# A graph layer with a routed expert block: routing in three ranges, slots scattered by indirect DMA

**Trace summary.** How to read it: one execution, slowest core, us unless ns; L and a number is a source line. 1 busy time by engine, 2 the same in 40 slices (tenths; PEclk the granted TensorE clock), 3 DMA queues, 4 the chain that set the end, 5 groups by cost and what they waited for, 6 DMA issues and landing times.

```text
span 1177.2 us, 24695 instructions
## 1 busy us (share of the span) xinstructions
PE 1100.6 (93%) x6450; PEld 948.7 (81%) x6451; DVE 404.3 (34%) x1171; ACT 534.9 (45%) x1560; POOL 492.0 (42%) x579
## 2 busy tenths in 40 slices
PE   7999799999748859999999999999999999999996
PEld 5668677555435559999999999999999999999995
DVE  4563794788458911111111111111111111111111
ACT  2656441346709934444444444444444444444441
POOL 2565777672200023444434444334443344433432
PEclk9999989999958979999999999999999999999998
DMA  8323213355700067787777777777777777777772
GB/s 269 111 87 91 57 49 129 123 163 187 271 24 1 1 205 215 218 229 227 225 224 214 228 229 225 225 216 222 231 225 225 220 218 228 228 226 222 214 214 45
DMA packets 145328, 210.73 MB, mean 179 GB/s; under 512 B 72784, under 2 KB 125264, under 8 KB 130704
## 3 DMA queue, kind: packets, MB, share of 16 engines
q1 hardware_dynamic: 119968, 175.20, 47.7%
q0 software_dynamic: 24080, 35.07, 13.1%
q10 hardware_dynamic: 1248, 0.08, 0.1%
HBM read 162.54 MB, written 47.77 MB: 179 GB/s over the span
## 4 chain that ended last, share of the span: by engine, by line
PE 85%; DVE 6%; POOL 2%; issue 2%; DMA 2%; ACT 1%; POOLq 0%; SPq 0%; ACTq 0%; DVEq 0%
PE bank L1324 32%; PE bank L1335 31%; PE bank L1101 12%; PE bank L1222 4%; PE bank L1308 2%; PE bank L1233 2%; POOL RING L396 1%; POOL RING L399 1%; PE bank L1096 1%; DVE X L1021 1%; DVE X L1020 1%; DMA al_table<-KX 1%; DMA RING<-x_table,GM 0%; DVE RING L810 0%; ACT X L618 0%
## 5 line engine op out<-in xcount | busy, mean ns | idle before, releaser
L655 ACT ACTIVATE HGT<-bank,GM 128x128 f32<-128x128 f32 x840 | 228.7, 384 | 409.4 <-PE bank L1324 409.4
L1335 PE MATMUL bank<-KX,HGT 128*128 x1680 | 379.8, 379 | 0.0
L1335 PEld LDWEIGHTS bank<-KX,HGT 128*128 128x128 f32 x1680 | 311.3, 190 | 38.0
L452 POOL DMA_INDIRECT rows_out<-RING,GM x105 | 167.4, 1595 | 353.5 <-DMA rows_out<-RING,GM 181.7
L1049 DVE TENSOR_TENSOR RING<-bank,X 128x256 f32<-128x256 f32 x105 | 44.6, 424 | 501.7 <-issue 410.2
L1324 PEld LDWEIGHTS bank<-RING,GM 128*128 128x128 f32 x1696 | 199.7, 194 | 4.1 <-ACT RING L646 1.4
L1324 PE MATMUL bank<-RING,GM 128*128 128x128 f32 x1696 | 200.1, 277 | 1.0 <-ACT RING L646 1.0
L1324 PEld LDWEIGHTS bank<-RING,KX 128*128 128x128 f32 x1664 | 193.9, 192 | 3.9 <-ACT RING L646 1.3
L1324 PE MATMUL bank<-RING,KX 128*128 128x128 f32 x1664 | 194.3, 275 | 1.0 <-ACT RING L646 1.0
L437 POOL DMA_INDIRECT RING<-x_table,GM x105 | 105.9, 1008 | 84.9 <-POOL GM L434 83.2
L434 POOL COPY GM<-X 128x1 int32 (+1 forms) x105 | 76.7, 730 | 102.8 <-DVE X L1039 93.2
(11 more groups left out here) (219 smaller groups left out, 1016.6 us busy)
## 6 DMA issues: line engine op xcount, KB each, us to landing
KX<-w_in SPq DMA_DIRECT2D x60, 1024.0 KB, 5.2
GM<-w_in SPq DMA_DIRECT2D x53, 1024.0 KB, 5.1
regroup<-RING SPq DMA_DIRECT2D x103, 128.0 KB, 5.4
RING<-regroup SPq DMA_DIRECT2D x103, 128.0 KB, 4.8
xt_table<-KX SPq DMA_DIRECT2D x7, 1036.0 KB, 4.6
X<-x_in SPq DMA_DIRECT2D x6, 896.0 KB, 11.1
rows_out<-X SPq DMA_DIRECT2D x7, 512.0 KB, 3.9
x_table<-KX SPq DMA_DIRECT2D x7, 512.0 KB, 3.2
```

The lines of the kernel that those rows point to most:

```text
L452: nc.gpsimd.indirect_dma_start(out=out, out_offset=bass.IndirectOffsetOnAxis(ap=idx[:, 2 + u:3 + u], axis=0), in_=yw[:, u, :], in_offset=N ...
L655: last = nc.scalar.activation(hidT[:, u, c * P:(c + 1) * P], bank[4 + 2 * u + c // HC][:, ds(c % HC * P, P)], ACT.Gelu, bias=b1_sb[:, ds(e ...
L1335: mm = nc.tensor.matmul(bank[1 + u][:, 0:C], hidT[:, u, c * P:(c + 1) * P], w2_all[:, ds(e * (2 * HC * C) + c * C, C)], start=(c == 0), st ...
```

**Timings so far.**

| what | value |
|---|---|
| median of 3 runs | 1178.02 us (1177.61 to 1178.45) |
| the profiled execution | 1178.98 us, span 1177.2 us |
| PE busy | 1100.6 us (93%) |
| DVE, ACT, POOL busy | 404.3, 534.9, 492.0 us |
| granted PE clock, mean | 0.967 |
| chain that ended last | PE 85%, DVE 6%, POOL 2%, DMA 2% |
| DMA | 210.73 MB, 179 GB/s over the span |

**Computes.**

```python
xt = layernorm(x)                                  # (6250, 256)
logits = xt @ Wr + br                              # 8 experts
top_p, top_idx = top_k(softmax(logits), 2)
weights = top_p / top_p.sum(-1)
xn = (xt - mean) * rsqrt(var + 1e-5)
xe = xn[None] * ln_g[:, None] + ln_b[:, None]      # by expert
h = gelu(einsum('end,edh->enh', xe, W1) + b1)      # hidden width 1024
y = einsum('enh,ehd->end', h, W2) + b2
out = x + (weights * y[top_idx]).sum()
```

**Modification.** The 49 token tiles are routed in three ranges (tiles 0 to 10, 11 to 24, 25 to 48). The first two ranges are chosen and placed inside the second pass, after its units 7 and 10; the third between the first expert tiles. The place of each token is computed as an address in a DRAM table `slots`, one column per (expert, tile of 128), and written there by 98 indirect DMAs of 128 rows of 8 bytes (token, weight); 22 of them stand in GpSimd's program before the expert tiles. Three lists name expert tiles: 14 that the first range fills, 28 that are full by the second, 63 for the rest; each reads its token numbers and weights from a copy of the table in SBUF that is loaded once per list. The one-hot operands, the 98 table matmuls and their helpers on ACT and DVE are gone. W1's second buffer moves, and the first two tiles go through the same regrouping in DRAM as the others. The number of expert tiles stays 105.

```diff
+RANGES = [(0, 11), (11, 25), (25, NT)]
+LISTS = [14, 28, FT - 42]
+LAT = [0, 14, 42, FT]
+COLS = NE * NT + 1
...
+        PLACED = {7: 0, 10: 1}
...
 # SyncE
+                if u == NU + 1:
+                    for t in range(2):
+                        store(t, t, 0)
+                        load(t, t, 0)
...
 # GpSimd
+            def scatter(first, last):
+                for j in range(first, last):
+                    t, k = j // 2, j % 2
...
+                    nc.gpsimd.indirect_dma_start(out=slots[:, :], out_offset=bass.IndirectOffsetOnAxis(ap=slot_i[:, t, k:k + 1], axis=0),
+                                                 in_=pay[:, t, k, :], in_offset=None).then_inc(s_scat, 16)
+            def load_slots(r):
+                pool.wait_ge(s_scat, 32 * RANGES[r][1])
+                nc.gpsimd.dma_start(tab[r], by_part).then_inc(l_tab[r], 16)
+            AHEAD = [(7, 0), (8, 4), (9, 9), (10, 14), (11, 20), (11, 22)]
...
+            def tile_of(t):
+                return pool.value_load(tc[0:1, ds(t, 1)], min_val=0, max_val=2 * COLS - 2)
-                nc.gpsimd.tensor_copy(idx[:, u:u + 1], gidx[:, ds(t, 1)]).then_inc(f_gi, 1)
+                nc.gpsimd.tensor_copy(idx[:, u:u + 1], tab_i[r][:, ds(tile_of(t), 1)]).then_inc(f_gi, 1)
...
+            for t in range(6, LAT[2] + 6):
+                enter(t)
+                gather(t, t % 2, t // 2, list_of(t))
                 add(t - 6, t % 2)
+                where(t - 5, 1 - t % 2, list_of(t - 5))
+                r = 1 if done < 2 * RANGES[1][1] else 2
+                more = min(2 * RANGES[r][1] - done, 3 if r == 1 else 2)
...
+                    scatter(done, done + more)
...
 # VectorE, in the second pass
+                if u in PLACED:
+                    place(PLACED[u])
+                    tiles(PLACED[u])
+                if u + 1 in PLACED:
+                    choose(PLACED[u + 1])
...
 # VectorE, at the first expert tiles
+            turn(0, 0, 0)
+            turn(1, 1, 0)
+            choose(2)
+            turn(2, 0, 1)
+            turn(3, 1, 1)
+            dve.wait_ge(l_tab[0], 16)
+            result(0, 0, 0)
+            turn(4, 0, 2)
+            place(2)
+            result(1, 1, 0)
+            turn(5, 1, 2)
+            tiles(2)
...
 # TensorE: gone
-            for s in range(2 * NT):
-                b = s % 4
...
-                nc.tensor.matmul(table, ohb[:, b, :], rv[:, b, :], start=False, stop=False).then_inc(t_mm, 1)
 # TensorE: new
+            def counted(r):
...
+                nc.tensor.matmul(at[:, 0:n * NE], ones, of(incl), start=True, stop=False)
+                if r:
+                    nc.tensor.matmul(at[:, 0:n * NE], ones, carry.unsqueeze(2).to_broadcast([P, NE, n]), start=False, stop=False)
+                nc.tensor.matmul(at[:, 0:n * NE], below, of(choE), start=False, stop=True)
...
+            hidden(0, 0, 0)
+            hidden(1, 0, 1)
...
+            pe.wait_ge(s_list, 1)
             second(0, 0)
+            counted(2)
```

More of the change, by code:

```diff
@@ L30 @@
 RR = (1 + EPS) ** -0.5
+RANGES = [(0, 11), (11, 25), (25, NT)]
+LISTS = [14, 28, FT - 42]
+LAT = [0, 14, 42, FT]
+COLS = NE * NT + 1
+assert all(128 * k <= 2 * P * b - NE * (P - 1) + P - 1 for k, (_, b) in zip(LAT[1:3], RANGES))
 def gps_layer(nc, x, edges, wk, wqT, wv, wgnn, attn, wproj, bproj, vecs, wg1, bg1, wg2,
@@ L77, in gps_layer @@
         logits = kall[:, 5632:5632 + NT * NE]
-        upper, cols = kall[:, 6024:6152], kall[:, 6152:6280]
-        tok = kall[:, 6280:6280 + 16 * NT].rearrange("p (j t) -> p j t", t=NT)
+        below, desc, br_sb = kall[:, 6024:6152], kall[:, 6152:6160], kall[:, 6160:6168]
+        pay = kall[:, 6168:6364].rearrange("p (t k c) -> p t k c", k=2, c=2)
+        slot_i = kall[:, 6364:6462].bitcast(i32).rearrange("p (t k) -> p t k", k=2)
+        valid, junk_at = kall[:, 6462:6463], kall[:, 6463:6464]
+        blank = kall[:, 6464:6464 + 2 * (COLS // 3)]
+        ones = kall[:, 6726:6854]
+        te, tc = (kall[0:1, 6854 + j * FT:6854 + (j + 1) * FT].bitcast(i32) for j in range(2))
+        used = kall[0:1, 7064:7073]
+        jj, junk_2 = kall[0:1, 8380:8443], kall[:, 8443:8444]
+        resets = [HGS[:, :, :].rearrange("p u c -> p (u c)")[:, NE * a:NE * b] for a, b in RANGES]
         c2 = kall[:, 7100:7612].rearrange("p (f c) -> p f c", f=NK)
@@ L116, in gps_layer @@
         xq = RING[:, 2304:2304 + 2 * C].rearrange("p (u c) -> p u c", u=2)
-        w1_tile = (GM[:, :, :].rearrange("p t c -> p (t c)")[:, 0:2048], kall[:, 0:2048])
+        w1_tile = (GM[:, :, :].rearrange("p t c -> p (t c)")[:, 0:2048], X[:, 5400:5400 + NK * HID])
         hidT = HGT[:, 0:4, :].rearrange("p g c -> p (g c)").rearrange("p (u c) -> p u c", u=2)
[L121 to L142, removed]
+        xat = [0]
+        def xtake(n):
+            xat[0] += n
+            return X[:, xat[0] - n:xat[0]]
+        NR = max(b - a for a, b in RANGES)
+        work, oh, choE, incl = xtake(NE * NR), [xtake(NE * NR) for _ in range(2)], xtake(NE * NR), xtake(NE * NR)
@@ new lines, in gps_layer @@
+        posb = xtake(NE * NR + NE)
+        mx, dd, sp_, lof, hif, fi = (xtake(2 * NR).rearrange("p (k t) -> p k t", k=2) for _ in range(6))
+        pi, lo, hi = (xtake(2 * NR).bitcast(i32).rearrange("p (k t) -> p k t", k=2) for _ in range(3))
+        df, ex, den = xtake(NR), xtake(NR), xtake(NR)
+        carry = xtake(NE)
+        cnt_i, full_i = (xtake(NE)[0:1, :].bitcast(i32) for _ in range(2))
+        full, upto_, delta, spare = (xtake(NE)[0:1, :] for _ in range(4))
+        JM = max(LISTS)
@@ L143, in gps_layer @@
+        ge, gd = (xtake(JM * NE)[0:1, :] for _ in range(2))
+        ev, cv = (xtake(JM)[0:1, :] for _ in range(2))
+        assert xat[0] <= RANGES[0][1] * XE
+        TABAT = 3000
+        tab = [X[:, TABAT + 2 * COLS * j:TABAT + 2 * COLS * (j + 1)] for j in range(3)]
+        tab_i = [a.bitcast(i32) for a in tab]
+        W1B = 5400
+        b2_all = X[:, W1B + NK * HID:W1B + NK * HID + NE * C]
         gm = GM[:, :, :].rearrange("p t c -> p (t c)")
-        flng_sb, flnb_sb, b1_sb, br_sb = gm[:, 2048:2064], gm[:, 2064:2080], gm[:, 2080:2144], gm[:, 2144:2152]
@@ L145, in gps_layer @@
[L145 to L146 removed]
+        flng_sb, flnb_sb, b1_sb = gm[:, 2048:2064], gm[:, 2064:2080], gm[:, 2080:2144]
         idx = gm[:, 2196:2200].bitcast(i32)
[L148 removed]
+        half = sb("half", [P, 1])
         bank = [ctx.enter_context(nc.psum_tensor(f"bank{b}", [P, 512], fp32)) for b in range(8)]
@@ L214, in gps_layer, with stored, pairs @@
         SCALED = [0, 0, 0, 0, 1, 2, 3, 4, 5, 7, 9, 10, 11, 12, 13, 14]
+        PLACED = {7: 0, 10: 1}
+        def stored(b, j):
+            return 16 * len([v for v in range(NU) if UNITS[v][0] < b and v % 2 == j])
+        def pairs(engine, a, b, step):
+            with engine.Fori(a // 2, b // 2) as i:
+                step(2 * i, 0, i)
+                step(2 * i + 1, 1, i)
         @block.sync
@@ L245, in _, with fetch_w1, store, load @@
             load_w2(1)
+            def fetch_w1(t, u):
+                if not (isinstance(t, int) and t < 2):
+                    sp.wait_ge(f_h, t - 1)
+                e = sp.value_load(te[0:1, ds(t, 1)], min_val=0, max_val=NE - 1)
+                sp.dma_start(w1_tile[u], w1[:, ds(e * (NK * HID), NK * HID)]).then_inc(f_w1[u], 16)
+            def store(t, u, h):
+                sp.wait_ge(f_gat[u], 16 * h + 16)
+                if not (isinstance(t, int) and t < 2):
+                    sp.sem_inc(s_held, 1)
+                    sp.wait_ge(f_ld[u], 16 * h)
+                    sp.sem_inc(s_held, 1)
+                sp.dma_start(by_row[u].rearrange("j p c -> p j c"), xs[:, u, :].rearrange("p (j c) -> p j c", j=4)
+                             ).then_inc(f_st[u], 16)
+            def load(t, u, h):
+                sp.wait_ge(f_st[u], 16 * h + 16)
+                if not (isinstance(t, int) and t < 2):
+                    sp.sem_inc(s_held, 1)
+                    sp.wait_ge(f_x, t - 1)
+                    sp.sem_inc(s_held, 1)
+                sp.dma_start(xr[:, u, :], by_chunk[u]).then_inc(f_ld[u], 16)
             done_w2 = 2
@@ L269, in _ @@
                     sp.dma_start(x4_t[:, a:b, :], xf[:, v % 2, 0:b - a, :]).then_inc(b_xfd[v % 2], 16)
[L270 to L295, removed]
             def step_w(s, u, h):
@@ L309, in _ @@
             step_w(1, 1, 0)
-            with sp.Fori(1, (FT - 4) // 2) as i:
-                step_w(2 * i, 0, i)
-                step_w(2 * i + 1, 1, i)
+            pairs(sp, 2, LAT[1] - 2, step_w)
+            sp.wait_ge(s_list, 2)
+            pairs(sp, LAT[1] - 2, LAT[2] - 2, step_w)
+            sp.wait_ge(s_list, 3)
+            pairs(sp, LAT[2] - 2, FT - 5, step_w)
             step_w(FT - 5, 0, (FT - 5) // 2)
@@ L316, in _ @@
             fetch_w1(FT - 1, 0)
[L318 removed]
+            sp.wait_ge(s_dummy, 16 * 5)
             sp.wait_ge(f_add, 16 * FT)
@@ L384, in _ @@
                     inverse_spreads2(BEFORE_GATHER[b])
```

(224 more changed lines are left out.)

318 lines of the change are left out of this document (149 added, 169 removed).

**Forecast.** PE was taken to bound the second pass and the expert tiles, but not the gap between: 1178 - 93 (earlier start) + 8 (pass stretch) + 8 (third range's chains) + 7 (scatters) = 1108 us, range 1088 to 1138.

**Effect.** The kernel now needs 5.1% less time.

| what | before | after |
|---|---|---|
| median | 1177.9 us (1177.61 to 1178.45, 4 runs) | 1118.33 us (1117.7 to 1118.98, 4 runs) |
| ratio, 95% interval | | 0.9494 (0.9477 to 0.951) |
| profiled execution, span | 1178.98 us, 1177.2 us | 1117.7 us, 1115.9 us |
| first expert matmul, by the trace | 423.92 us | 358.99 us |
| from there to the end | 753.3 us | 756.9 us |

The account below looks back on a forecast made before the run.

Parts of the forecast that it names:

- The gap is the only place to win: Between second pass and first expert matmul, 109.9 us without needed PE work; the 105 tiles stay, so only this can shrink.
- First expert matmul at 331 us, or 339 with the pass stretched by 8 us: Start of expert tiles 93 us earlier, near 331 us; two routing chains in the second pass give back 8 us.
- From the end of the pass to the first tile: Last rows at about 318 us, then regrouping store 5.4 us, load 4.8 us, transpose and scaled rows before the first matmul.
- 8 us for the third range's chains: Between the first transposes: these chains, and the second tile's load waiting for the first's, cost 8 us.
- 7 us for scatters among the tiles: Beside expert tiles: 76 of 98 scatters at about 1.07 us each on POOL fit, but with extra column loads cost 7 us.
- The sum: Whole kernel: 1178 - 93 + 8 + 8 + 7 = 1108 us.
- The strongest way to end slower: GpSimd's ordered queue paces all 105 tiles at 8.2 us instead of 7.17, adding 108 us, about 1195 us; slower: 0.05.
- the two terms of 8 us: 8 us for stretching the second pass, and 8 us for the third range's chains and the second tile's load wait.

**Why the forecast of 1108 us came out at 1118 us.**

**The main cause of the gain.** Before, 107 us lay between PE's last projection (316.72 us) and the first expert matmul (423.92). After, 20.0 us do (339.03 to 358.99). The table was the larger part: the kernel before with its 98 table steps left out took 1123.3 us instead of 1176.7. But what replaces it is dearer if it stands in the same place: with all 98 scatters ahead of the first tile the kernel took 1215.1 us, 38 us more than before, as each holds GpSimd for 1.26 us. It is the split that makes the change a gain: the first 14 tiles need 22 of the 98 scatters, and the other 76 run beside expert tiles in GpSimd's idle time; with the third range's chains and counts they cost 3.6 us there. That the first two ranges are placed beside the pass adds less: with both placed behind it the kernel took 1128.8 us, some 10 us more.

**The gap is the only place to win.** Held. The 105 tiles take 756.9 us against 753.3, so the gain is the earlier start, 64.9 us. (The forecast took 314.05 us as the end of the pass's matmuls; that is the end of a piece of the chain of waits, and PE's last projection ended at 316.72.)

**First expert matmul at 331 us, or 339 with the pass stretched by 8 us.** Missed: 358.99 us, 20.0 us later. The step that failed is the size of the stretch. The forecast saw that DVE had 5.74 us free in 20 us and PE none, and put 8 us for two routing chains. It was 22.3 us, 14.3 more. DVE runs its program in order, so the banks that PE waits for are emptied only when the instructions ahead are done, and the counts themselves hold one of these banks: PE stopped for 1.65, 3.42, 6.75 and 1.31 us, 13.1 in all. The counting matmuls took 3.0 us, and the matmuls after the two long stops some 6.2 us more than before (after the longest, the granted clock was 0.50 for 10.4 us, where before PE kept 0.98 over 300 to 320 us). Two runs show that the placement is the cause. With both ranges placed behind the pass, the last projection ended at 317.1 us, as before. With only the second range's chains moved behind the pass it ended at 326.65 us instead of 335.11, and the kernel took 1108.3 us against 1116.4.

**From the end of the pass to the first tile.** 20.0 us from PE's last projection, where the forecast left 14.3 (331 - 316.72): the other 5.7 us of the late start. The forecast let the first two gathers run during the second pass and held the start by the last rows alone. But the first gathers were issued at 344.55 and 348.26 us, after the pass, as they need the table's load, which waits for the last of 22 scatters. The last rows came 8.6 us after PE's last projection, where they came 1.0 us after it before, as GpSimd computes the scales that DVE needs between the rows of two units, and its program had one of these steps (a power, x to -0.5) behind the table's load and a gather. Taking these waits away bought almost nothing: with these powers earlier the kernel took 0.9493 of the time before, with the table's load issued 23 us earlier 0.9479, against 0.9494. In both runs PE's last projection also ended earlier, and 21.6 and 20.8 us still lay between it and the first tile. The first gather then took 6.4 and 7.3 us, where it took 2.9 us in a quiet stretch, and in the second of these runs the regrouping store took 8.0 us instead of 2.9, beside 3 MB of fetches and 1.3 MB of stored rows. That this crowd is the cause is argued, not shown. The Trainium skill, "DMA: Bandwidth & Descriptors", section "Issuing engines are not separate DMA queues", says that transfers of all issuing engines end on the same 16 DMA engines and interleave. The trace agrees in that GpSimd's gather was slow beside SyncE's transfers, and so were W1's first two fetches, 8.6 and 10.1 us against medians of 5.1 and 5.2 us over the kernel before.

**8 us for the third range's chains, 7 us for scatters among the tiles.** Both too high. The third range's chains on DVE left no hole in PE (19.83 and 20.00 us busy in the first two 20 us after 360), as DVE needs little for a tile, and the second tile's matmuls followed the first's without a stop, though its load waited for the first's. Together with the scatters all this cost 3.6 us, 11.4 less than the 15 forecast; 1.3 us of it are the third range's counting matmuls.

**The sum.** Start 20.0 us later than forecast, tiles 11.4 us less: 8.6 us of the 10.3 missed. The other 1.7 us lie between traces and medians: the trace before is of an execution 1.0 us above the median that the forecast started from, the trace after of one 0.6 us below its own. So 1118 us lies near 1108 partly by luck, as two terms erred in opposite directions.

**The strongest way to end slower** was GpSimd pacing all tiles at 8.2 us. It did not: 7.21 us a tile, PE busy 743.08 of 756.9 us. (Its price of 1195 us leaves out the two terms of 8 us; with them it would be 1209.)

**Open.** How much of the 20 us between the pass and the tiles goes if the fetches move out of the way was not tried, nor a placement of the first range in pieces small enough for DVE to keep up.

**What to carry to other kernels.**

Work that is moved beside a full engine is priced by the stops it gives that engine through the in-order program of its helper, and by the slower matmuls behind the long stops, not by the helper's free share: here 22.3 us instead of 8. A dearer replacement can still win if it can be cut so that the consumer needs only its first piece; cut it, and spread the rest over the helper's idle time. Before a wait at a hand-over is taken away, look at what is issued there: here the tiles started at 358.99, 357.73 and 355.94 us as one wait after the other was shortened.

**What the runs showed of the hardware.**

- An indirect DMA held GpSimd about as long for few bytes as for many: 128 rows of 8 bytes took 996 ns a time, 128 rows of 1 KB 999 ns, and scatters back to back stood 1.26 us apart. The kind counts, though: the indirect add of 128 rows of 1 KB took 1599 ns. The Trainium skill, "DMA: Bandwidth & Descriptors", section "SWDGE vs HWDGE vs iDMA", says that the descriptors of DMAs issued from GpSimd are computed by one of its cores in software. The equal prices of the first two fit a cost by descriptor, but no run here varied the number of rows.
- A stop of PE can cost more than itself. After the 6.75 us stop, eight matmuls of 384 columns took 5.49 us instead of 2.85, at a granted clock of 0.50 from 304.5 to 314.9 us, which is the lower of the two levels, 1.2 and 2.4 GHz. The length of the stop alone did not decide it: after a stop of 1.65 us the clock stayed at 1.00 (266.9 to 269.7 us), while in the run with the second range behind the pass a stop of 1.41 us was followed by a clock of 0.62 from 299.0 to 303.5 us and by eight such matmuls in 4.54 us. The Trainium skill, "TensorE: Matmul & The Clock Gate", section "What's actually happening", says that the lower level is the default and activity releases the higher one; the trace agrees in that the clock was low behind the long stop and came back under steady matmuls.
- A 128 KB store took 2.87 us in one run and 7.96 in another that issued it 8 us earlier, into 3 MB of fetches and 1.3 MB of other stores.
